# Routing with the shared groups' VectorE work placed between its steps, the inversion in two rounds, and the last shared group ahead of the first batch's transposes

**Profile.** One profiled execution on the slowest core, in us unless ns is written; L12 is line 12 of the kernel. 1 busy time (PEld: TensorE's weight loads), 2 busy tenths in 40 slices (PEclk: granted clock), 3 DMA queues, 4 the chain that ended last, 5 costly groups with the idle time before them and its releaser, 6 DMA issues.

```text
span 1768.1 us, 27314 instructions
## 1 busy us (share of the span) xinstructions
PE 1676.0 (95%) x8974; PEld 858.9 (49%) x8975; DVE 1242.3 (70%) x2378; ACT 939.4 (53%) x1875; POOL 552.2 (31%) x747
## 2 busy tenths in 40 slices
PE   6999999999999999999998999888989999889998
PEld 3233333333423333322274799544646474657995
DVE  6888878888798888898276433676676867764334
ACT  1577767777677766777742333254453637323331
POOL 3223012221113112110414466202425161643770
PEclk9899999999999999999999999998999999999999
DMA  4412222201322111220323222400000000052226
GB/s 97 78 18 33 37 44 54 37 14 24 61 37 37 37 26 13 37 37 1 112 79 123 86 91 86 131 19 0 1 7 1 6 1 24 1 191 87 88 91 205
DMA packets 68223, 95.14 MB, mean 54 GB/s; under 512 B 11514, under 2 KB 53179, under 8 KB 67852
## 3 DMA queue, kind: packets, MB, share of 16 engines
q1 hardware_dynamic: 58514, 71.46, 16.7%
q0 software_dynamic: 7584, 20.65, 3.8%
q10 hardware_dynamic: 2010, 1.53, 0.4%
HBM read 44.13 MB, written 22.81 MB: 38 GB/s over the span
## 4 chain that ended last, share of the span: by engine, by line
PE 76%; POOL 8%; issue 6%; DVE 6%; ACT 2%; DMA 2%; SPq 1%; DVEq 0%; POOLq 0%; ACTq 0%
PE ps L1193 14%; PE ps L1166 14%; PE ps L1181 13%; PE ps L1431 4%; PE ps L1523 3%; PE ps L1143 3%; PE ps L1513 3%; PE ps L1383 3%; PE ps L1337 3%; PE ps L1342 2%; POOL experts_y L739 2%; PE ps L1441 2%; POOL XR L734 2%; PE ps L1300 1%; PE ps L1506 1%
## 5 line engine op out<-in xcount | busy, mean ns | idle before, releaser
L1690 DVE TENSOR_REDUCE MX<-ps 128x1 f32<-128x512 f32 x1024 | 644.4, 682 | 61.7 <-PE ps L1166 54.1
L902 ACT ACTIVATE PB<-ps 128x512 f32<-128x512 f32 x1024 | 543.8, 599 | 219.3 <-PE ps L1181 218.3
L1166 PE MATMUL ps<-KS,QS 96*128 96x512 bf16 x1024 | 395.3, 388 | 7.3 <-DVE MX L1690 3.2
L1181 PE MATMUL ps<-QS,KS 99*128 99x512 bf16 x1024 | 346.7, 380 | 2.3 <-ACT PB L902 2.3
L1193 PE MATMUL ps<-PB,VQ 128*32 128x512 f32 x2048 | 273.5, 605 | 0.1
L1166 PEld LDWEIGHTS ps<-KS,QS 96*128 96x128 bf16 x1024 | 99.2, 97 | 306.5 <-DVE MX L1690 236.1
L1181 PEld LDWEIGHTS ps<-QS,KS 99*128 99x128 bf16 x1024 | 99.6, 98 | 125.4 <-ACT PB L902 56.2
L1431 PE MATMUL ps<-XRT,WT 128*128 128x128 f32 x1248 | 152.2, 275 | 3.0 <-DVE WT L1929 3.0
L1431 PEld LDWEIGHTS ps<-XRT,WT 128*128 128x128 f32 x1248 | 145.6, 192 | 3.5 <-issue 1.9
L734 POOL DMA_INDIRECT XR<-experts_x,IDX x78 | 80.1, 1027 | 77.3 <-PE ps L1422 55.1
L1935 DVE TENSOR_TENSOR HT<-ps,SGR 128x256 f32<-128x256 f32 x78 | 33.2, 425 | 94.2 <-ACT SGR L982 94.2
(11 more groups left out here) (252 smaller groups left out, 2480.6 us busy)
## 6 DMA issues: line engine op xcount, KB each, us to landing
QS<-HML SPq DMA_DIRECT2D x186, 64.0 KB, 2.9
KS<-HML SPq DMA_DIRECT2D x90, 128.0 KB, 4.6
ARENA<-in_w_gu SPq DMA_DIRECT2D x16, 512.0 KB, 7.1
experts_x<-XS SPq DMA_DIRECT2D x16, 512.0 KB, 2.9
XS<-experts_y SPq DMA_DIRECT2D x16, 512.0 KB, 5.2
XIN<-in_x SPq DMA_DIRECT2D x16, 256.0 KB, 3.8
X<-in_x SPq DMA_DIRECT2D x4, 1024.0 KB, 10.6
WD<-in_w_down SPq DMA_DIRECT2D x2, 2048.0 KB, 9.5
```

What stands on the lines that cost most here:

```text
L902: act.activation(PB[:, ks % 2, m, :], ps[:, (step * QH + m) % SCORE_BANKS, :], ACT.Exp, scale=float(HD) ** -0.5).then_inc(exp_done, 1)
L1166: pe.matmul(ps[:, ROW_BANK + unit % ROW_BANKS, :], QS[0:ROWS, q % STACKS, half, m, qt * P:(qt + 1) * P], KS[0:ROWS, q % STACKS, m, kh * HA ...
L1181: pe.matmul(ps[:, n % SCORE_BANKS, :], KS[0:SROWS, slot, m, kt * P:(kt + 1) * P], QS[0:SROWS, slot, half, m, :], start=True, stop=True).th ...
L1690: dve.tensor_reduce(MX[:, g % 2, n:n + 1], ps[:, ROW_BANK + unit % ROW_BANKS, :], AX.X, ALU.max).then_inc(max_taken, 1)
```

**Timings so far.**

| | before |
|---|---|
| median of the runs | 1769.33 us |
| the profiled execution, its time | 1769.86 us |
| its span | 1768.1 us |
| mean granted TensorE clock | 0.984 |
| PE, DVE, ACT, POOL busy | 95%, 70%, 53%, 31% |
| first routing, about | 942 to 977 us |
| tail of the first mixture, about | 1109 to 1155 us |
| second routing, about | 1562 to 1600 us |

**Task.**

```python
logits = x @ router_w                      # 8 experts
expert_idx = jnp.argmax(logits, axis=-1)
score = jax.nn.sigmoid(jnp.max(logits, axis=-1))
xs = x * score[:, None]
for e in range(n_experts):
    m = (expert_idx == e)[:, None]
    xe = jnp.where(m, xs, 0.0)
    h = jax.nn.silu(xe @ gate_w[e]) * (xe @ up_w[e])
    out = out + jnp.where(m, h @ down_w[e], 0.0)
shared = jax.nn.silu(x @ shared_gate_w) * (x @ shared_up_w) @ shared_down_w
return (out + shared).reshape(S, B, Dm)
```

**Change tried.** In the routing, `gated_up(n, 2, 0)`, `add_shared(0)` and `gated_up(n, 2, 1)` stand between VectorE's steps 23 to 26, instead of together after them. TensorE does the inversion's chunks 0 and 1 after `gate_up(n, 3, 0)` and chunks 2 and 3 after `gate_up(n, 3, 1)`, instead of all four after the former. In the tail of the first mixture, TensorE does `gate_up(0, 7, ·)` ahead of `normalized(0)` instead of behind it, and ScalarE's order follows. No instruction is added or taken away.

```diff
@@ ScalarE, mixture
                 for t in range(EARLY, GROUPS):
-                    if n == 0 and t == GROUPS - 1:
-                        normalized_out(0)
                     for m in range(FT):
                         silu(n, t, m)
+                if n == 0:
+                    normalized_out(0)
@@ TensorE, mixture
                 for t in range(2, EARLY):
                     for m in range(FT):
                         gate_up(n, t, m)
-                        if (t, m) == (3, 0):
-
-                            for c in range(HOT_CHUNKS):
+                        if t == 3:
+
+                            for c in (2 * m, 2 * m + 1):
                                 pe.wait_ge(route, n * ROUTE_STEPS + 27 + c)
                                 for k in range(HOT):
                                     tile = c * HOT + k
@@ TensorE, mixture
                 for t in range(EARLY, GROUPS):
+                    for m in range(FT):
+                        gate_up(n, t, m)
                     if n == 0 and t == GROUPS - 1:
                         normalized(0)
-                    for m in range(FT):
-                        gate_up(n, t, m)
                     if t > EARLY:
                         down(t - 1)
                 down(GROUPS - 1)
@@ VectorE, routing
                 dve.scalar_tensor_tensor(PROW[:, :], PTILE[:, :], -float(P), POSF[:, :], ALU.mult, ALU.add).then_inc(route, 1)
+                gated_up(n, 2, 0)
                 dve.tensor_tensor(TIH[:, :, :], over_places(PTILE[:, :]), places(IOTA[:, 0:MT]), ALU.is_equal).then_inc(route, 1)
+                add_shared(0)
                 done(24)
                 dve.tensor_tensor(TIT[:, :, 0, :], TIH[:, :, :], over_places(IOTA[:, 0:NT]), ALU.mult).then_inc(route, 1)
+                gated_up(n, 2, 1)
                 dve.tensor_scalar(TIT[:, :, 1, :], TIH[:, :, :], PNUMBER[:, 0:1], 1.0, ALU.mult, ALU.mult).then_inc(route, 1)
-                for m in range(FT):
-                    gated_up(n, 2, m)
-                add_shared(0)
                 for c in range(HOT_CHUNKS):
```

**Effect.** About level: a run takes 0.36% more time than it did.

The changed kernel took 1776.26 us (median of 20 runs, 1770.57 to 1782.55), the kernel before 1769.45 us (20 runs, 1767.90 to 1773.65). The ratio is 1.0036, with a 95% interval of 1.0028 to 1.0044: slower by 6.4 us (5.0 to 7.8) by that ratio; the two medians lie 6.8 us apart.

A forecast was written before the change was run, and what follows sets the result against it. TensorE was taken to set the pace in both routings, VectorE and TensorE by turns in the tail; -5 (routings) + 5 (tail) + 2 (clock before down(2)) = +2 us, 1771.5 us, between 1764.5 and 1777.5.

The forecast's parts named there:

- The wait for a slot: First mixture's tail: VectorE stops after four of eight XN tiles until the transposes begin, about 3.2 us later.
- The clock behind it: Tail: after some 9 us of TensorE idle, down(7) may run at half speed, 3 us more.
- The whole tail: First mixture's tail: 5 us lost, from the later adds and down(7) and its possible half speed.
- The routing: Both routings: waits removed less new idle gain 5 us in all; 2 us counted against that for a lower clock.
- 3.0 and 5.9 saved: Before and in down(1): wait of 2.98 us gone in both routings, half speed gone in the second; 3.0 and 5.9 us.
- 2 of spared waits: Routing's inversion: splitting it spares about 2 us of waits for ROWHOT.
- 3.6 of new idle: Before down(2): it follows add_shared(1) by no less than 3.6 us, and TensorE idles, as gate_up(3, 1) is already done.
- the stated 1.3 and 3.7: Net gain after the new idle: 1.3 us in the first routing, 3.7 in the second, 5 in all.
- the 2 us for the clock behind the new idle: Before down(2): the new idle of 3.6 us can lower the clock, at 3 us a time; 2 us counted.
- The way to a slower end: Clock falls in both routings and the tail: -5 + 6 + 6.5 = +7.5 us, 1777 us.
- slower by over 0.3%: Whole kernel: slower 0.18, within 0.3% 0.67, faster by over 0.3% 0.15.

**Why the prediction was right in its direction and small in its size.**

**The main cause, as measured.** The change made the kernel 6.4 us slower (ratio 1.0036), and the new order of the first mixture's tail is all of it: with that part alone the kernel took 1775.36 us against 1769.29, with the routing's part alone 1769.45. In the tail two things add up. TensorE does the last shared group's gate and up matmuls before the first batch's transposes, so VectorE finds the four slots of its buffer full and waits 3 us, and all that follows is 3 us later. TensorE then idles 9.6 us instead of 0.2, its granted clock falls from 2.4 to 1.2 GHz, and the last down projection, down(7), takes 5.4 to 6.2 us instead of 3.7. With meaningless matmuls in that gap the tail alone took 1771.07 us; with the transposes interleaved, which takes away VectorE's wait, 1772.25; with both 1768.69, the time before. So of the 6.1 us of the tail the clock is 2.5 us by the tail's rows and 4.3 by taking it away alone, and the wait about 3 by either.

**The wait for a slot** was forecast from the times of the trace before: TensorE busy until 6.9 us after the previous down projection, the normalized tiles ready 3.2 us after it, so VectorE stuck for about 3.2 and down(7) late by 3. Measured: a wait of 2.94 us (3.23 with the tail alone), and down(7) 3.1 us late. Right. The 3.2 us of the wait was given without its working; the times beside it make 2.7 us from VectorE's fourth tile to the first transpose, and the measured wait lasted 0.7 us beyond that transpose's start.

**The clock behind it** was taken at 2 to 3 us, from the one place in the trace before where a down projection had run at half clock. Within the tail it measured 1.8 us in the profiled execution and 2.5 with the tail alone. The whole tail was put at 5 us; its stretch grew by 4.9 and 5.5 us, the kernel by 6.1 us with the tail alone. Right within about a microsecond. The trace before had another fall in this very tail, behind 3.18 us of idle before the transposes: 16 records of 128x256 took 1.93 us there instead of 1.07, and the four behind them 3.44 instead of 1.88. The prediction didn't name it. The change took it away, and nothing was gained, as VectorE set the pace there.

**The routing** was forecast at -5 us from the waits, plus 2 for a lower clock. With the routing's part alone, the two stretches from the logits to group 4 would have been 5.2 us shorter at full clock. That the -5 held is in part luck. Its own terms (3.0 and 5.9 saved, 2 of spared waits, 3.6 of new idle) give 1.4 and 4.3 us and not the stated 1.3 and 3.7, and the new idle before down(2), the down projection of group 2 behind the routing's inversion, put at 3.6 us or more, was 4.6. The 5.9 counts a fall of the clock before the change as if every execution had it. The profiles with the old routing, five kernels, hold ten such idles of 2.97 to 2.99 us before down(1), the one of group 1: behind five the projection took 5.14 to 6.60 us, behind the other five 3.69. **The step that was mis-sized is the 2 us for the clock behind the new idle.** It comes to the clock falling in one case of three, at 3 us each; in both profiles it fell in both routings, and cost 1.8 + 2.9 = 4.7 us with the routing alone, and 2.9 + 1.8 = 4.6 in the full change. So the routing brought nothing (ratio 1.0004, 0.9995 to 1.0013) where the sum had -3. With -5.2, +4.7 and the tail's 6.1 the sum is +5.6, near the measured 6.4; the sum of the prediction was +2. The way to a slower end that it named, a fallen clock in all three places, at +7.5 us, is what the profile of the changed kernel shows.

**The range and the chances.** 1776.26 us lies near the top of the range of 1764.5 to 1777.5, and slower by over 0.3% had been given 0.18. Those chances fit a clock that mostly holds. The one idle before a down projection that cost nothing in the trace before, 2.98 us long, was shorter than the new ones: with waits of 4.5 us and more before a down projection, all seven showed the fall.

The Trainium skill, in "TensorE: Matmul & The Clock Gate", Part 1, says that "the default state is throttled, and activity releases the throttle", and its table has two states, 1.2 and 2.4 GHz. The traces agree: the same 16 records took 3.6 to 3.7 us at full clock and 6.6 us where the clock was low nearly throughout, with values between where it rose or fell on the way. The same section says of the rise of the clock at a kernel's start that its place varies from run to run. The runs show a spread in the middle of the kernel as well: the same idle of 2.98 us cost 1.5 to 2.9 us in some profiles and nothing in others, and 20 executions of the changed kernel lie between 1770.6 and 1782.6 us, with mean clocks of 0.978 to 0.986, the higher ones in the faster executions.

**What stays open.** The stages behind the tail have the same code in all kernels here, yet the Mamba stage took 407.0 us in the profiles of the changed kernel and of both with the right filling, 409.1 with the routings alone, 410.5 with too much filling, 410.8 before, and 412.8 with the tail alone and with the interleaved tail. That is the clock again: VectorE's busy time in the stage is the same within 0.2 us in all eight, TensorE's runs from 363.9 to 370.8 us for the same matmuls. Whether a gap in the tail moves where the clock falls later, or whether single executions only differ, one profile each doesn't tell. So it is open why the filling saved 4.3 us and only 2.5 of them in the tail. Open too is where the typical execution of the full change loses its time: most of the 20 have a mean clock of 0.978 to 0.982, and the profiled one has 0.986 and took 5 us less than the median.

**What to carry to other kernels.**

A piece of work that fills a producer's wait can, moved ahead of the consumer's step, block the producer through a buffer with few slots: before moving it, count how many items the buffer holds against how many the producer writes in a row. When waits are moved rather than removed, add them up place by place, and put the price of a lower TensorE clock on every place that ends with an idle of several microseconds: here each of the seven from 4.5 us up before a down projection, and five of ten at 3.0 us. It counts only where TensorE sets the pace. Where such an idle can't be avoided, matmuls without use in it can be worth their while (here 4.3 us), if their length is measured first. No kernel here came out faster than before.

**What the runs showed of the hardware that was not expected.**

- A float32 matmul of 128x512 appears as two records, 0.86 us together at full clock. A filling reckoned at half of that overran by 7.7 us in the tail and by 2.5 us in each routing, and made the kernel 6 us slower instead of faster.
- Four profiles held an idle of 4.5 us or more on TensorE before a down projection, seven in all: 4.54, 4.55, 4.61 (twice), 6.59, 9.60 and 9.61 us. The projection behind was slowed in each, to 5.38 to 6.53 us from 3.62. How much bears no relation to the length of the idle: 4.61 us led to 6.49 in one place and to 5.38 in the other. Ten idles of 2.97 to 2.99 us before down(1), in five profiles, slowed it five times, and one of 2.37 us before down(7) did not.
- VectorE's steps between the inversion's result and add_shared(1) took 2.8 us in the first routing before and 3.75 in both after: four of the ten, each 0.2 us in the second routing before, took 0.44 to 0.50. No run isolates the cause, and it is most of the difference between 3.6 and 4.6 us of idle.
